# Ending a graph layer: a fixed range of nodes for the last group, its node tile made from SBUF, and three node tiles side by side

## The chip, the cores and the metric

The kernel runs on one core of one Trainium2 chip. The metric is the device time in microseconds (us) of one execution; three executions gave a median of 2001.54 us (2001.38 to 2005.58). Every row below comes from one more execution, taken by the hardware profiler: it took 2003.87 us, of which 2002.1 us lie between its first and its last instruction (its span) and 1.77 us around them.

## The reference, cut to what matters

A layer of a graph network over 12,500 nodes of 128 features and 200,000 edges, sorted by receiver (`dst`).

```python
h = relu(layernorm(x))                                         # 12500 x 128
pre = h[src] @ w1a + h[dst] @ w1b + edge_attr @ w1c + b1       # 200000 x 256
rel_effects = relu(pre) @ w2 + b2                              # 200000 x 128
agg_effects = segment_sum(rel_effects, dst)                    # 12500 x 128
out = x + relu([h, agg_effects] @ u + c1) @ u2 + c2            # 12500 x 128
```

Since the second layer of the edge network is linear, the kernel sums relu(pre) and a count over the edges of a node first (256 + 2 columns), and applies w2 and b2 to the sums: effects = sums @ w2 + count x b2.

## The kernel before, in words

**Stage 0** (some 90 us) normalises x in 25 quads of four tiles of 128 nodes, keeps the transposed features of all nodes in SBUF (`hT_all`), writes P = h @ w1a to DRAM, and turns the receivers of each group of edges into local numbers: receiver minus first receiver of the group (`count_locals`). GpSimd (POOL) makes a few constants and then fetches rows of x for five of the groups.

**The edge stage** works through 112 groups (NG) of 1792 edges, the last one the last 1792 edges of the list. The receivers of a group lie within a window of 128 nodes that starts at its first receiver. A group is seven pairs of tiles of 128 edges. For a pair POOL gathers two times 128 rows of P (L608), TensorE (PE) transposes the edge features (L1167), makes pre (L1190 to L1194, ten matmuls), and sums the pair into the window by a one-hot matrix (L1223, L1224, four matmuls). ScalarE (ACT) and VectorE (DVE) split values into a high and a low part (L755, L978; L761, L998) and make the one-hot matrices (L723, L765; L990); DVE adds the gathered rows (L967). After the seventh pair DVE adds the window's earlier sums to the new ones (L1019). SyncE (SP) stores the 128 x 258 window to `sums_dram` (L491) and, once this store has landed, loads the next window (L453), since windows overlap.

**The node stage** runs inside the edge stage. 98 node tiles (NTR) of 128 nodes follow the groups at a distance of LAG + 2 = 17: tile t is made in the steps of group t + 17, one slot per pair. SP loads its sums from DRAM (L459) and x (L467, L464 for the last one, of 84 nodes). The slots are: transpose the sums (L1131, copied by L731), times w2 (L1138), add count x b2 (L945), transpose (L1142, copied by L736), two halves of the hidden layer (L1150, L1151, relu by L742), the output (L1155, L1156), plus x (L954), store (L476, L472). All tiles share two PSUM banks, and each slot waits for the one before. Since tile 94 is beside group 111, the last, three tiles are left behind the edges: 95, 96 and 97. Tiles 96 and 97 take their sums from DRAM, after the last window has been stored.

**Order.** Each engine has a fixed order in its own code: `run` unrolls steps and puts five stretches of groups into loops (`GROUP_LOOPS`). PE, ACT and DVE step pair by pair (`edge_step`), SP group by group (`group_step`), two groups ahead for the loads. SP's queue is in order: an item that waits holds up those behind it. In step 110 SP stores window 108, loads window 109 and the sums and x of tile 93, and stores tile 92; then it begins step 111, with the loads of group 111 (L427, L431, L435 `e_in`, L439).

If any group's receivers don't fit its window, or its start lies too far from 128 nodes per group (`find_faults`), all engines take a slow general path instead (`either`).

Of the kernel before, what the change touches and what calls it, by code (L numbers as in the profile page):

```python
# [5 lines left out]
def bass_gnn_preln_layer_kernel(nc, x, src, dst, edge_attr, re_w1, re_b1, re_w2, re_b2,  # L6
# [20 lines left out]
    ALU = mybir.AluOpType  # L27
# [3 lines left out]
    L = 128  # L31
# [35 lines left out]
    NSTEP = NTR + LAG + 2  # L67
    NZ = max(NT + 1, NG + 4)

# [7 lines left out]
    with ctx:  # L77
# [29 lines left out]
        fill_col = sb("fill_col", [L, 1])  # L107
        ones = sb("ones", [L, L])
# [5 lines left out]
        x_ring = sb("x_ring", [L, RING * QUAD, D])  # L114
        x_src = sb("x_src", [L, NX * TG, D])
# [116 lines left out]
        s = type("Sems", (), {n: sem(n) for n in names})  # L232
# [14 lines left out]
        node_bank = bank[6:8]  # L247
        pre = [b[:, :].rearrange("p (t c) -> p t c", t=2) for b in pre_bank]
# [89 lines left out]
        with nc.Block() as block:  # L338

            @block.sync  # L340
            def _(sp):
# [135 lines left out]

                def group_step(g):
                    if g.within(NG):
                        load_group(g)  # L480
                    if g.back(-2).within(NG):
                        load_idx(g.back(-2))
                    if g.back(-4).within(NZ):
                        zero_tile(g.back(-4))
                    stored = g.back(2)
                    if stored.within(NG):
                        node = window(stored)
                        node_after = window(g.back(1)) if g.back(1).within(NG) else None
# [3 lines left out]
                        if g.back(1).within(NG):  # L492
                            load_window(g.back(1), node_after, [g.back(-1)])
                        elif stored.k == NG - 1:
                            sp.wait_ge(s.win_st, 16 * NG)
                    t = g.back(LAG + 2)
                    if t.within(NTR):
                        load_sums(t)
                    if t.back(1).within(NTR):
                        store_out(t.back(1))  # L500

                def windowed():
                    sp.wait_ge(s.local_st, 32)
                    sp.wait_ge(s.hT_ok, NQ)
                    sp.wait_ge(s.zeroed, 1)
                    sp.wait_ge(s.begins_in, 32)
                    for t in range(4):
                        zero_tile(Step(t))
                    run(sp, 2, lambda g: (load_window(Step(0), window(Step(0)), [Step(t) for t in range(3)]) if g.k == 1 else None, group_step(g)))
                    loops = [(a - 2, b - 2) for a, b in GROUP_LOOPS]  # L510
                    run(sp, NSTEP + 1 - 2, lambda g: group_step(g.back(-2)), 4, loops)

                def general():
# [36 lines left out]
                    run(sp, NTR + 1, node_tile, 2, [rounded(4, NTR - 1, 2)])  # L550

                either(sp, windowed, general)
                for b in range(2):
                    sp.wait_ge(o_st[b], 16 * ((NTR + 1 - b) // 2))

            @block.gpsimd
            def _(pool):
# [17 lines left out]
                pool.wait_ge(s.tail_cols, 2)  # L575
                for column, fill in ((keep_col, 0.0), (fill_col, OUTSIDE)):
                    nc.gpsimd.affine_select(out=column[:], in_=column[:], compare_op=ALU.not_equal, fill=fill, base=-(NG - 1),
                                            pattern=[[0, 1]], channel_multiplier=1).then_inc(s.tail_cols, 1)
# [69 lines left out]
            def _(act):  # L648
# [28 lines left out]
                for q in range(NQ):  # L677
# [5 lines left out]
                    if q == 4:  # L683
                        act.wait_ge(s.local_ok, 1)
                        nc.scalar.activation(spread[0:NG, :], local[0:NG, :], ACT.Abs, bias=middle[0:NG, 0:1]).then_inc(s.spread_ok, 1)
                        act.wait_ge(s.tail_cols, 4)
# [58 lines left out]
                def edge_step(u):  # L745
# [26 lines left out]
                    if g.back(LAG + 2).within(NTR):  # L772
                        node_slot(at - 1, g.back(LAG + 2))

                def windowed():
                    act.wait_ge(s.local_st, 32)
                    take_distance(Step(0))
                    q_hi(Step(0))
                    run(act, NSTEP * PAIRS, edge_step, UNROLL, EDGE_LOOPS)

# [21 lines left out]
            def _(dve):  # L802
# [136 lines left out]

                def take_effects(t):  # L940
# [16 lines left out]
                def edge_step(u):  # L957
# [11 lines left out]
                    if at == 1 and g.back(LAG + 3).within(NTR):  # L969
                        finish_tile(g.back(LAG + 3))  # L970
                    if at == 3 and g.back(LAG + 2).within(NTR):
                        take_effects(g.back(LAG + 2))
# [39 lines left out]
                    if at == 4 and g.back(1).within(NG):  # L1012

                        w = g.back(1)
                        dve.wait_ge(s.sums_ps, PAIRS * (w.i + 1))
                        dve.wait_ge(s.win_in, 16 * (w.i + 1))
                        if w.least(2):
                            dve.wait_ge(s.win_st, 16 * (w.i - 1))
                        nc.vector.tensor_tensor(win_out[:, w.k % 2, :], sums_bank[w.k % 2][:, 0:AW], win[:, :], ALU.add).then_inc(s.win_ok, 1)  # L1019

                def windowed():
                    q_lo(Step(0))
                    run(dve, NSTEP * PAIRS + 2, edge_step, UNROLL, EDGE_LOOPS)

# [52 lines left out]
            def _(pe):  # L1077
# [97 lines left out]
                def edge_step(u):  # L1175
# [24 lines left out]
                    if t.within(NTR):  # L1200
# [5 lines left out]
                    if at == 0 and t.back(1).within(NTR):  # L1206
                        node_slot(6, t.back(1))
# [18 lines left out]

                def windowed():
# [3 lines left out]
                    run(pe, NSTEP * PAIRS + 1, edge_step, UNROLL, EDGE_LOOPS)  # L1231

# [52 lines left out]
```

## Time and profile before

| | |
|---|---|
| time, median of 3 | 2001.54 us (2001.38 to 2005.58) |
| profiled execution, its time | 2003.87 us |
| its span | 2002.1 us |
| PE busy | 1915.6 us (96%) |
| DVE busy | 1753.3 us (88%) |
| ACT busy | 1520.7 us (76%) |
| POOL busy | 1490.0 us (74%), 1498 gathers of P |
| mean granted TensorE clock | 0.987 |
| DMA | 458.62 MB, mean 229 GB/s |

Busy time is the sum over an engine's instructions; the busy share of PE is nine tenths or more in most of the 40 slices of the span, and seven tenths in the last one, where the DMA queues move 95 GB/s. Matmuls are pipelined: the duration of one holds its way through the array, and the next one starts before it ends. A matmul of full float32 operands shows as two instructions (x2), a transpose as one.

### The profile page before, as it was taken

Reading aid. Unit: us, or ns where it says so; the run is one execution under the profiler, and the core shown is the slowest. Engines: PE = TensorE matmul, PEld = TensorE weight load, DVE = VectorE, ACT = ScalarE, POOL = GpSimd, SP = SyncE. Lnnn points to the kernel's source line nnn. Section 1 sums busy time; section 2 is a strip of 40 time slices with the busy share of each in tenths; the row PEclk is TensorE's granted clock in tenths of the full one; section 3 lists DMA queues with packets and bytes.
Section 4 is the critical chain, followed back from the end, with each engine's and each line's share of the span. In section 5 each row is a group of like instructions: output and inputs, shape, how many; then the busy total and the mean of one; then the engine's idle time right before and its main releaser. Section 6 shows DMA issues by size and latency. Waiting matters only on the chain.

```text
span 2002.1 us, 58505 instructions
## 1 busy us (share of the span) xinstructions
PE 1915.6 (96%) x15352; PEld 1849.0 (92%) x15352; DVE 1753.3 (88%) x4093; ACT 1520.7 (76%) x3786; POOL 1490.0 (74%) x1586
## 2 busy tenths in 40 slices
PE   5699998899999999999999999999999999999997
PEld 4589988899999998999999999999999999999996
DVE  8669988879999999799999997999999978999995
ACT  5568877678788887788887877877887777888884
POOL 7777777777777777777777777777777777777772
PEclk9989999999999999999999999999999999999997
DMA  9977777777777777777777877778788778777883
GB/s 265 300 228 228 226 239 203 205 219 234 239 233 232 233 236 227 207 237 240 239 234 233 234 230 203 235 234 233 240 238 240 226 208 234 233 234 232 239 237 95
DMA packets 274924, 458.62 MB, mean 229 GB/s; under 512 B 74770, under 2 KB 196754, under 8 KB 274818
## 3 DMA queue, kind: packets, MB, share of 16 engines
q1 hardware_dynamic: 199802, 256.19, 41.3%
q0 software_dynamic: 74144, 201.03, 35.6%
q8 instruction: 44, 0.72, 0.2%
q14 instruction: 62, 0.51, 0.1%
q10 hardware_dynamic: 872, 0.17, 0.1%
HBM read 399.05 MB, written 50.83 MB: 225 GB/s over the span
## 4 chain that ended last, share of the span: by engine, by line
PE 66%; DMA 10%; DVE 10%; issue 7%; POOL 4%; SPq 2%; ACT 2%; DVEq 0%; ACTq 0%; POOLq 0%
PE bank L1190 7%; PE bank L1194 7%; PE bank L1223 7%; PE bank L1191 7%; PE bank L1193 6%; PE bank L1192 6%; PE bank L1224 6%; PE bank L1167 6%; DMA e_in<-in_edge_attr 6%; POOL area L608 4%; DMA area<-P_dram,idx 2%; DVE bank L967 2%; PE bank L1138 2%; PE bank L1122 2%; PE bank L1155 2%
## 5 line engine op out<-in xcount | busy, mean ns | idle before, releaser
L608 POOL DMA_INDIRECT area<-P_dram,idx x1498 | 1417.6, 946 | 456.9 <-issue 408.8
L761 ACT ACTIVATE hhi<-bank 128x512 fp32r<-128x512 f32 x784 | 473.5, 604 | 298.0 <-DVE bank L967 184.4
L967 DVE TENSOR_TENSOR bank<-bank,area 128x512 f32<-128x512 f32 x749 | 518.5, 692 | 34.8 <-DMA area<-P_dram,idx 19.4
L998 DVE SCALAR_TENSOR_TENSOR hlo<-bank,hhi 128x512 fp32r<-128x512 f32 x784 | 537.8, 686 | 10.9 <-ACT hhi L761 1.6
L1190 PE MATMUL bank<-whi,ehi 128*128 128x256 f32 x1568 | 513.0, 327 | 10.8 <-DVE hlo L998 9.8
L978 DVE TENSOR_TENSOR elo<-bank,ehi 128x256 fp32r<-128x256 f32 x784 | 329.5, 420 | 145.9 <-ACT ehi L755 130.5
L1223 PE MATMUL bank<-hhi,oh 128*128 128x258 f32 x1568 | 449.0, 308 | 0.0
L1194 PE MATMUL bank<-Qlo,ohT 128*128 128x256 f32 x1568 | 441.1, 281 | 0.0
L1191 PE MATMUL bank<-wlo,ehi 128*128 128x256 f32 x1568 | 440.0, 281 | 0.0
L1192 PE MATMUL bank<-whi,elo 128*128 128x256 f32 x1568 | 439.3, 280 | 0.0
L1193 PE MATMUL bank<-Qhi,ohT 128*128 128x256 f32 x1568 | 439.1, 280 | 0.0
L1224 PE MATMUL bank<-hlo,oh 128*128 128x258 f32 x1568 | 411.8, 283 | 0.0
L723 ACT ACTIVATE dist<-row,minus_part 128x256 f32<-128x256 bf16 x784 | 393.1, 501 | 11.8 <-DMA row<-local_row_dram 11.8
L765 ACT ACTIVATE ohT<-dist,one_col 128x256 fp32r<-128x256 f32 x784 | 395.1, 504 | 0.0
L1190 PEld LDWEIGHTS bank<-whi,ehi 128*128 128x128 f32 x1568 | 296.9, 189 | 37.3 <-issue 31.9
L1167 PE MATMUL bank<-ident,e_in 128*128 128x128 f32 x1568 | 301.6, 274 | 25.6 <-DVE oh L990 12.2
L990 DVE TENSOR_TENSOR oh<-bank,col 128x256 fp32r<-128x256 f32 x751 | 311.7, 415 | 0.4
L1223 PEld LDWEIGHTS bank<-hhi,oh 128*128 128x128 f32 x1568 | 299.1, 191 | 3.1
L1191 PEld LDWEIGHTS bank<-wlo,ehi 128*128 128x128 f32 x1568 | 298.7, 191 | 1.0
L755 ACT CAST ehi<-bank 128x256 fp32r<-128x256 f32 x784 | 291.2, 371 | 9.9 <-PE bank L1196 5.1
L1224 PEld LDWEIGHTS bank<-hlo,oh 128*128 128x128 f32 x1568 | 298.4, 190 | 0.2
L1193 PEld LDWEIGHTS bank<-Qhi,ohT 128*128 128x128 f32 x1568 | 296.1, 189 | 0.0
(98 smaller groups left out, 2434.9 us busy)
## 6 DMA issues: line engine op xcount, KB each, us to landing
e_in<-in_edge_attr SPq DMA_DIRECT2D x112, 896.0 KB
row<-local_row_dram SPq DMA_DIRECT2D x112, 448.0 KB
area<-P_dram,idx POOLq DMA_INDIRECT x1498
sums_dram<-zeros SPq DMA_DIRECT2D x116, 129.0 KB
win<-sums_dram SPq DMA_DIRECT2D x112, 129.0 KB
sums_dram<-win_out SPq DMA_DIRECT2D x112, 129.0 KB
P_dram<-area SPq DMA_DIRECT2D x25, 512.0 KB, 5.2
S_in<-sums_dram SPq DMA_DIRECT2D x98, 129.0 KB
```

Source lines behind the costliest of these rows:

```text
L608: nc.gpsimd.indirect_dma_start(out=P_in[:, b, t, :], out_offset=None, in_=P_dram[:, :], in_offset=bass.IndirectOffsetOnAxis(ap=idx[:, g.k ...
L761: nc.scalar.activation(hhi[:, v.k % 2, :, 0:HID], pre[v.k % 2], ACT.Relu).then_inc(s.hi_ok, 1)
L967: nc.vector.tensor_tensor(pre[b], pre[b], P_in[:, g.k % 2, 2 * at:2 * at + 2, :], ALU.add).then_inc(s.pre_ok, 1)
L998: nc.vector.scalar_tensor_tensor(hlo[:, b, :, 0:HID], pre[b], 0.0, hhi[:, b, :, 0:HID].bitcast(f32), ALU.max, ALU.subtract).then_inc(s.lo_ ...
L1167: mm = nc.tensor.transpose(eT_bank[u.k % 2][:, t * L:(t + 1) * L], e_in[:, g.k % 2, 2 * at + t, :], ident[:, :])
L1190: nc.tensor.matmul(o, ehi[:, b, of_tile], whi[:, :], start=True, stop=False)
L1191: nc.tensor.matmul(o, ehi[:, b, of_tile], wlo[:, :], start=False, stop=False)
L1192: nc.tensor.matmul(o, elo[:, b, of_tile], whi[:, :], start=False, stop=False)
L1193: nc.tensor.matmul(o, ohT[:, b, t, :], Qhi[:, g.k % 2, :], start=False, stop=False)
L1194: mm = nc.tensor.matmul(o, ohT[:, b, t, :], Qlo[:, g.k % 2, :], start=False, stop=not from_x(g))
L1223: nc.tensor.matmul(o, oh[:, b, t, :], hhi[:, b, t, :], start=(at == 0 and t == 0), stop=False)
L1224: mm = nc.tensor.matmul(o, oh[:, b, t, :], hlo[:, b, t, :], start=False, stop=(at == PAIRS - 1 and t == 1))
```

## The change

The last group's window starts at node 12500 - 128 = 12372 (`LASTW`), whatever its first receiver is: a column `last_col` gives it to `count_locals`, and `window` gives the constant. So every node below 12372 is final when window 110 is stored. The last window is not stored any more; it stays in `win_out`. Node tiles 0 to 94 (NTN = 95) run as before. Three tiles are left to a piece of code of their own behind the edge steps: nodes 12160 to 12287 and 12288 to 12371, whose sums are loaded from DRAM behind window 110 (`end_S`), and nodes 12372 to 12499, straight from `win_out`. Each has PSUM banks of its own. Their order of instructions is written out for PE, ACT and DVE. The product with w2 is turned round, so that it comes out transposed, and b2 comes in by a third matmul with the count as a row: there is no transpose of the effects and no L945. Their x and b2 are loaded in SP's step 110 by four DMAs (`load_end`), into the ring of stage 0. Not shown below: the general path's waits, moved into it, and the bounds NTR changed to NTN.

```diff
+    ENDS = 3
+    NTN = NTR - ENDS
+    NSTEP = NTN + LAG + 2
+    LASTW = N - WIN
+        end_bank = [(bank[7], bank[6], bank[7]), (bank[0], bank[1], bank[0]), (bank[2], bank[3], bank[4])]
+        end_node = [NTN * L, (NTN + 1) * L, LASTW]
...
# SP, window(g)
+                    if g.turn is None and g.k == NG - 1:
+                        return LASTW
...
+                def load_end():
+                    sp.wait_ge(s.end_zero, 1)
+                    sp.dma_start(end_b2[L - 2:L - 1, :], re_b2.rearrange("(o n) -> o n", o=1)).then_inc(s.end_const_in, 16)
+                    for i in range(ENDS):
+                        sp.dma_start(end_x[:, i, :], x[end_node[i]:end_node[i] + L, :]).then_inc(s.end_const_in, 16)
...
# SP, group_step
-                    if stored.within(NG):
+                    if stored.within(NG - 1):
...
+                        if stored.turn is None and stored.k == NG - 2:
+                            sp.wait_ge(s.win_st, 16 * (NG - 1))
+                            for i in range(2):
+                                sp.dma_start(end_S[:, i, :], sums_dram[end_node[i]:end_node[i] + L, :]).then_inc(s.end_S_in, 16)
+                        load_window(g.back(1), node_after, [g.back(-1)])
+                    if stored.turn is None and stored.k == NG - 4:
+                        load_end()
...
+                    for i in range(ENDS):
+                        sp.wait_ge(s.end_o_ok, i + 1)
+                        sp.dma_start(out[end_node[i]:end_node[i] + end_rows[i], :], end_o[0:end_rows[i], i, :]).then_inc(s.end_st, 16)
...
# POOL
+                nc.gpsimd.memset(last_col[:], 0.0).then_inc(s.tail_cols, 1)
+                pool.wait_ge(s.tail_cols, 3)
+                for column, fill in ((keep_col, 0.0), (fill_col, OUTSIDE), (last_col, float(LASTW))):
...
# DVE, count_locals
-                    nc.vector.tensor_copy(first[0:NG, :], recv[0:NG, 0:1]).then_inc(s.first_ok, 1)
+                    dve.wait_ge(s.tail_cols, 6)
+                    nc.vector.tensor_scalar(first[0:NG, :], recv[0:NG, 0:1], keep_col[0:NG, 0:1], last_col[0:NG, 0:1],
+                                            ALU.mult, ALU.add).then_inc(s.first_ok, 1)
...
# ACT, behind the edge steps
+                def finish_end():
+                    act.wait_ge(s.end_T_ps, 1)
+                    nc.scalar.copy(end_ST[:, 0, :], end_bank[0][0][:, 0:3 * L]).then_inc(s.end_ST_act, 1)
+                    act.wait_ge(s.end_eff_ps, 1)
+                    nc.scalar.copy(end_effT[:, 0, :], end_bank[0][1][:, 0:L]).then_inc(s.end_eff_act, 1)
+                    act.wait_ge(s.end_T_ps, 3)
+                    nc.scalar.copy(end_ST[:, 2, :], end_bank[2][0][:, 0:3 * L]).then_inc(s.end_ST_act, 1)
+                    act.wait_ge(s.end_U_ps, 1)
+                    for k in range(2):
+                        nc.scalar.activation(end_Us[:, 0, k, :], end_bank[0][2 * k][:, k * L:(k + 1) * L], ACT.Relu,
+                                             bias=c1[:, k:k + 1]).then_inc(s.end_U_act, 1)
+                    act.wait_ge(s.end_eff_ps, 3)
+                    nc.scalar.copy(end_effT[:, 2, :], end_bank[2][1][:, 0:L]).then_inc(s.end_eff_act, 1)
+                    act.wait_ge(s.end_U_ps, 3)
+                    nc.scalar.activation(end_Us[:, 2, 0, :], end_bank[2][0][:, 0:L], ACT.Relu,
+                                         bias=c1[:, 0:1]).then_inc(s.end_U_act, 1)
# DVE, behind the edge steps (end_zero: a memset of end_b2 ahead of them)
+                def finish_end():
+                    dve.wait_ge(s.end_const_in, 16 * (ENDS + 1))
+                    dve.wait_ge(s.end_T_ps, 2)
+                    nc.vector.tensor_copy(end_ST[:, 1, :], end_bank[1][0][:, 0:3 * L]).then_inc(s.end_ST_dve, 1)
+                    add_window(Step(NG - 1))
+                    dve.wait_ge(s.end_eff_ps, 2)
+                    nc.vector.tensor_copy(end_effT[:, 1, :], end_bank[1][1][:, 0:L]).then_inc(s.end_eff_dve, 1)
+                    dve.wait_ge(s.end_U_ps, 2)
+                    end_relu(1, 0)
+                    end_relu(1, 1)
+                    end_add(0)
+                    dve.wait_ge(s.end_U_ps, 3)
+                    end_relu(2, 1)
+                    end_add(1)
+                    end_add(2)
# PE: the pieces for tile i
+                def end_transpose(i, S):      # 3 transposes: columns 0, 128 and 130 on of the sums
+                def end_effects(i):           # 3 matmuls: w2 (two halves) and b2, times the transposed sums
+                def U_of_h(i, k):             # 1 matmul, half k, from hT_all
+                def U_of_effects(i, k):       # 1 matmul, half k, from end_effT
+                def end_U(i):                 # the 4 matmuls of both halves
+                def end_out(i):               # 2 matmuls with u2 and one for the bias
# PE, their order
+                    run(pe, NU + 2, edge_step, UNROLL, EDGE_LOOPS)
+                    pe.wait_ge(s.oh_ok, NU - 1)
+                    pe.wait_ge(s.end_S_in, 32)
+                    for i in range(2):
+                        end_transpose(i, end_S[:, i, :])
+                    edge_step(Step(NU + 2))
+                    pe.wait_ge(s.o_ok, NTN)
+                    pe.wait_ge(s.oh_ok, NU)
+                    pe.wait_ge(s.end_const_in, 16 * (ENDS + 1))
+                    pe.wait_ge(s.end_ST_act, 1)
+                    end_effects(0)
+                    pe.wait_ge(s.end_ST_dve, 1)
+                    end_effects(1)
+                    pe.wait_ge(s.win_ok, NG)
+                    end_transpose(2, win_out[:, (NG - 1) % 2, :])
+                    pe.wait_ge(s.end_eff_act, 1)
+                    end_U(0)
+                    pe.wait_ge(s.end_eff_dve, 1)
+                    end_U(1)
+                    pe.wait_ge(s.end_ST_act, 2)
+                    end_effects(2)
+                    for k in range(2):
+                        U_of_h(2, k)
+                    pe.wait_ge(s.end_U_act, 2)
+                    end_out(0)
+                    pe.wait_ge(s.end_eff_act, 2)
+                    for k in range(2):
+                        mm = U_of_effects(2, k)
+                    mm.then_inc(s.end_U_ps, 1)
+                    pe.wait_ge(s.end_U_dve, 2)
+                    end_out(1)
+                    pe.wait_ge(s.end_U_act, 3)
+                    pe.wait_ge(s.end_U_dve, 3)
+                    end_out(2)
```

## Rows read from the trace of the kernel before

**Rows 1.** Windows: busy us of each engine, then clock, DMA share, GB/s.
```profile
1975.00:1976.00 1.00, 0.85 (x8) 0.67 (x7) 0.75 (x3) 0.58 (x2) 0.00 (x0) 1.00 0.00 0
...
1978.00:1979.00 1.00, 0.68 (x4) 0.52 (x4) 0.01 (x1) 0.14 (x2) 0.00 (x0) 1.00 0.00 0
...
1981.00:1982.00 1.00, 0.74 (x4) 0.55 (x3) 0.23 (x1) 0.00 (x0) 0.00 (x0) 0.50 0.51 135
...
1977.00:2002.10 25.10, 15.61 (x59) 11.28 (x57) 2.35 (x7) 3.75 (x11) 0.00 (x0) 0.58 0.10 28
```

**Rows 2.** Chain that ended last, in order of time: start us, us, what.
```profile
1977.58 0.44 DVE win_out L1019
...
1978.16 2.09 DMA sums_dram<-win_out
...
1980.35 2.17 DMA S_in<-sums_dram
...
1982.56 0.70 PE bank L1131 x2
...
1991.43 0.67 PE bank L1131 x2
...
1999.84 0.29 DVE o_out L954
```

**Rows 3.** Timeline: start us, us, engine, line; last sums, last store.
```profile
1976.81 0.37 PE L1223 MATMUL bank<-hhi,oh 128*128 128x258 f32 x1
...
2000.16 0.35 SPq L472 DMA_DIRECT2D out_x<-o_out  x1
```

**Rows 4.** Chain of waits inside dense PE work (last group).
```profile
1957.89 0.22 PE bank L1167 x2
...
1959.30 0.44 PE bank L1155 x4
```

**Rows 5.** Groups by line and shape from 1950 us on: busy us, mean ns.
```profile
L967 DVE TENSOR_TENSOR bank<-bank,area 128x512 f32<-128x512 f32 x12 | 8.3, 693 | 0.5 <-DMA area<-P_dram,idx 0.4
...
L761 ACT ACTIVATE hhi<-bank 128x512 fp32r<-128x512 f32 x12 | 7.2, 601 | 5.3 <-PE bank L1224 2.8 <-DVE bank L967 2.4
...
L742 ACT ACTIVATE U<-bank,c 128x128 f32<-128x128 f32 x10 | 3.7, 366 | 7.6 <-PE bank L1151 7.5
...
L731 ACT COPY ST<-bank 128x256 f32<-128x256 f32 x4 | 1.5, 372 | 5.5 <-PE bank L1131 5.5
L954 DVE TENSOR_TENSOR o_out<-bank,x_in 128x128 f32<-128x128 f32 x5 | 1.4, 287 | 15.1 <-PE bank L1156 15.1
...
L736 ACT COPY effT<-bank 128x128 f32<-128x128 f32 x4 | 1.1, 266 | 6.1 <-PE bank L1142 6.0
```

**Rows 6.** Timeline of SP's step 110 and what follows on PE.
```profile
1940.42 0.35 SPq L453 DMA_DIRECT2D win<-sums_dram  x1
1940.88 0.37 SPq L459 DMA_DIRECT2D S_in<-sums_dram  x1
...
1944.83 0.38 PE L1131 MATMUL bank<-ident,S_in 128*128 128x128 f32 x2
...
1955.36 0.44 PE L1167 MATMUL bank<-ident,e_in 128*128 128x128 f32 x2 [0.58 <-DMA e_in<-in_edge_attr]
...
1972.15 0.35 SPq L453 DMA_DIRECT2D win<-sums_dram  x1
```

**Rows 7.** SP's waits from 1930 us on: us in total, times, longest us.
```profile
SPq L453 <- DMA sums_dram<-win_out: 9.7, 3, 3.8
```

**Rows 8.** Timeline of an output group at the lower clock.
```profile
1989.63 1.22 PE L1155 MATMUL bank<-u,U 128*128 128x128 f32 x4 [0.46 <-ACT U L742]
...
1990.50 0.45 PE L1156 MATMUL bank<-biases,pick 128*128 128x128 f32 x1
```

**Rows 9.** Timelines: POOL's first fetch; DVE's first instruction of the edge stage.
```profile
4.32 1.10 POOL L584 DMA_INDIRECT x_src<-in_x,x_idx  x1 [1.66 <-DMA x_idx<-in_src]
...
102.43 0.42 DVE L938 TENSOR_TENSOR Qlo<-bank,Qhi 128x256 fp32r<-128x256 f32 x1 [11.21 <-ACT Qhi L714]
```

More of the change, by code:

```diff
@@ L114, in bass_gnn_preln_layer_kernel, with __init__, __call__ @@
         x_ring = sb("x_ring", [L, RING * QUAD, D])
+        of_ring = x_ring[:, :, :].rearrange("p t d -> p (t d)")
+        class Ring:
+            def __init__(self):
+                self.at = 0
+            def __call__(self, *shape):
+                n = 1
+                for extent in shape:
+                    n *= extent
+                a = of_ring[:, self.at:self.at + n]
+                self.at += n
+                assert self.at <= RING * QUAD * D
+                if len(shape) == 2:
+                    a = a.rearrange("p (a b) -> p a b", a=shape[0])
+                if len(shape) == 3:
+                    a = a.rearrange("p (a b c) -> p a b c", a=shape[0], b=shape[1])
+                return a
+        ring = Ring()
+        end_b2 = ring(D)
+        end_S = ring(2, AW)
+        end_x = ring(ENDS, D)
+        end_ST = ring(ENDS, 3 * L)
+        end_effT = ring(ENDS, L)
+        end_Us = ring(ENDS, 2, L)
+        end_o = ring(ENDS, D)
         x_src = sb("x_src", [L, NX * TG, D])
@@ L485, in group_step @@
                     stored = g.back(2)
-                    if stored.within(NG):
+                    if stored.within(NG - 1):
                         node = window(stored)
-                        node_after = window(g.back(1)) if g.back(1).within(NG) else None
+                        node_after = window(g.back(1))
                         sp.wait_ge(s.win_ok, stored.i + 1)
@@ L550, in general @@
                     run(sp, NTR + 1, node_tile, 2, [rounded(4, NTR - 1, 2)])
+                    for b in range(2):
+                        sp.wait_ge(o_st[b], 16 * ((NTR + 1 - b) // 2))
                 either(sp, windowed, general)
-                for b in range(2):
-                    sp.wait_ge(o_st[b], 16 * ((NTR + 1 - b) // 2))
             @block.gpsimd
@@ L778, in windowed @@
                     q_hi(Step(0))
[L779 removed]
+                    run(act, NU + 2, edge_step, UNROLL, EDGE_LOOPS)
+                    finish_end()
                 def general():
@@ L938, in q_lo, with add_window @@
                     nc.vector.tensor_tensor(Qlo[:, g.k % 2, :], node_bank[1][:, 0:HID], Qhi[:, g.k % 2, :].bitcast(f32), ALU.subtract).then_inc(s.Qlo_ok, 1)
+                def add_window(w):
+                    dve.wait_ge(s.sums_ps, PAIRS * (w.i + 1))
+                    dve.wait_ge(s.win_in, 16 * (w.i + 1))
+                    if w.least(2):
+                        dve.wait_ge(s.win_st, 16 * (w.i - 1))
+                    nc.vector.tensor_tensor(win_out[:, w.k % 2, :], sums_bank[w.k % 2][:, 0:AW], win[:, :], ALU.add).then_inc(s.win_ok, 1)
                 def take_effects(t):
@@ L968, in edge_step @@
                     g, at = u.group(PAIRS), u.k % PAIRS
-                    if at == 1 and g.back(LAG + 3).within(NTR):
+                    if at == 1 and g.back(LAG + 3).within(NTN):
                         finish_tile(g.back(LAG + 3))
-                    if at == 3 and g.back(LAG + 2).within(NTR):
+                    if at == 3 and g.back(LAG + 2).within(NTN):
                         take_effects(g.back(LAG + 2))
@@ L1011, in edge_step, with end_relu, end_add @@
                         q_lo(g.back(-1))
[L1012 to L1019, printed above, removed]
+                    if at == 4 and g.back(1).within(NG - 1):
+                        add_window(g.back(1))
+                def end_relu(i, k):
+                    nc.vector.tensor_scalar(end_Us[:, i, k, :], end_bank[i][2 * k][:, k * L:(k + 1) * L], c1[:, k:k + 1], 0.0,
+                                            ALU.add, ALU.max).then_inc(s.end_U_dve, 1)
+                def end_add(i):
+                    dve.wait_ge(s.end_o_ps, i + 1)
+                    nc.vector.tensor_tensor(end_o[:, i, :], end_bank[i][1][:, L:2 * L], end_x[:, i, :], ALU.add).then_inc(s.end_o_ok, 1)
+                def finish_end():
[13 more added lines that the diff above has]
+                    end_add(2)
                 def windowed():
+                    nc.vector.memset(end_b2[:, :], 0.0).then_inc(s.end_zero, 1)
                     q_lo(Step(0))
-                    run(dve, NSTEP * PAIRS + 2, edge_step, UNROLL, EDGE_LOOPS)
+                    run(dve, NU + 2, edge_step, UNROLL, EDGE_LOOPS)
+                    finish_end()
                 def general():
@@ L1199, in edge_step @@
                     t = g.back(LAG + 2)
-                    if t.within(NTR):
+                    if t.within(NTN):
                         if at == 2 and not t.least(1):
@@ L1205, in edge_step @@
                         node_slot(at - 1, t)
-                    if at == 0 and t.back(1).within(NTR):
+                    if at == 0 and t.back(1).within(NTN):
                         node_slot(6, t.back(1))
```

47 lines of the change are left out of this document (34 added, 13 removed).

## The prediction, made before the changed kernel ran

> **What bounds the kernel now.** I read the page first: PE is busy 96% of the span, so over the edge stage the time is set by PE's stream, which the change leaves alone. Only the last slice is loose. So I cut the end by the windows view: from 1977.0 on PE is busy 15.6 of 25.1 us at a mean granted clock of 0.58 [rows 1]. Then the chain of waits, in order of time, says what these 25 us are [rows 2]: the last window sum on DVE at 1977.58, its store (2.09), the load of tile 96's sums (2.17), one node tile from 1982.56 to 1991.43 (8.87 us), the last one from 1991.43, whose DVE sum starts at 1999.84, and an output store from 2000.16 to the end of the span at 2002.1, 1.94 us [rows 3]. In the two tiles each engine works for a fraction of a microsecond and hands over: latency, not work. The edge work itself ends with PE's last four sums, which start at 1976.81 [rows 3]; four at 0.12 us apart end their stream at 1977.3 to 1977.4.
>
> **Part 1: what goes.** Between the window sum's start (1977.58) and the last store's issue (2000.16) lie 22.58 us. The store of window 111 and the load behind it, and the two tiles in a row, all go. The window sum stays where it is: it waits for the last sums, and these for DVE's low half of the last pair, which nothing new precedes. Tile 95's slots between the last sums go, and six transposes come before the last four sums; these fit into the 0.7 us that PE spends there now waiting and on tile 95.
>
> **Part 2: what comes, by PE's stream.** Inside dense work two transposes take 0.22 us and two float32 matmuls of 128 columns (four instructions) 0.44 [rows 4]: 0.11 per instruction. A tile is now 3 transposes (0.33), effects of 3 matmuls (0.66), hidden layer of 4 matmuls (0.88), output of two matmuls and a bias of one instruction (0.55). Behind the last four sums, from 1977.38, PE runs: effects 0 and 1 (1.32) to 1978.70; the window sum is ready by 1978.02, so the transposes of tile 2 go on at once, to 1979.03; hidden 0 and 1 (1.76) to 1980.79; effects 2 (0.66) to 1981.45; two matmuls from h (0.44) to 1981.89; output 0 (0.55) to 1982.44; two matmuls from effects (0.44) to 1982.88; output 1 (0.55) to 1983.43; output 2 (0.55).
>
> Does a handover stop this stream? Copies by shape [rows 5]: ACT takes 0.372 for 128x256 from PSUM and 0.601 for 128x512, so 0.49 for the 384 columns; DVE 0.287 for 128 and 0.693 for 512, so 0.56; ACT 0.266 for a copy and 0.366 for a relu of 128. I followed each:
> - Tile 0's transposes end about 1976.1, ACT's copy 1976.6, before 1977.38. Tile 1's copy on DVE fits between the low half (ends 1976.74) and the window sum: done 1977.3, so the window sum isn't moved. Bound: 0 to 0.2.
> - Tile 2's transposes are out at 1979.2, ACT's copy at 1979.7; PE wants it at 1980.79. Tile 0's relus (2 x 0.37) end at 1980.8, wanted at 1981.89.
> - The last link is the tight one: hidden 2 done at about 1983.05 (0.17 behind the stream), ACT and DVE take half each (0.37 and 0.29), so output 2 starts at 1983.45, not 1983.43, and its stream ends at 1984.0. Result 0.15 later, DVE's sum 0.29, handover: SP's store is issued at 1984.5. With 1.94 us behind it, as now, the span ends at **1986.45**.
> Nine waits stand in this stream, each of them met beforehand by this count; if each cost 0.15 after all, that is 1.4 more, the upper end of this term. Below, nothing can undercut the 6.6 us of stream by more than some tenths.
>
> **Part 3: the loads behind window 110.** SP puts the two sums ahead of the window load that stands at 1972.15 [rows 6]; issues are 0.46 apart (1940.42 to 1940.88), so the window load goes 0.93 later, to 1973.1. Today three loads go out from 1972.15 on, and in 1975.0 to 1976.0 the DMA share is 0.00 [rows 1], so all have landed by 1975.0. The new ones move 387 KB instead of 322: landed by about 1975.3. PE wants the sums at 1975.6, DVE the window at 1977.5. Cost 0, at worst 0.3.
>
> **Part 4: four DMAs more in SP's step 110.** This is the cost I believe in. They stand between the window load (1940.42) and the load of tile 93's sums (1940.88), which moves by 4 x 0.46 = 1.84 to 1942.72. PE's transposes of tile 93 are at 1944.83 [rows 6], and all matmuls are queued behind them. How long does such a load take? 2.17 us when the queues are quiet [rows 2]; in this part of the kernel SP waited 9.7 us in three waits for the store of the same size, 3.2 each, 3.8 at most [rows 7]. At 3.2 it lands at 1945.92: PE stalls 1.1 us (0.1 to 1.7). The loads of group 111 behind it don't move, since tile 92's store in front of them waits for DVE until 1943.6. So PE arrives later at the place where it now waits 0.58 us for `e_in` [rows 6], and gets that back: net **+0.5** (0 to 1.1; to 2.4 if the three loads of x take their time ahead of it on the same queue). POOL doesn't wait for PE here.
>
> **Part 5: at nothing.** POOL's memset and select: its first fetch waits 1.66 us for a DMA [rows 9], two column instructions fit in. DVE's `first` is one small instruction for another. The memset of end_b2 falls into DVE's 11.21 us of waiting before the edge stage [rows 9]. Without that cover each costs under 0.3 us. The last three stores are issued as results come; only the last shows.
>
> **Sum.** Span 1986.45 + 0.5 = 1986.95, against 2002.1: 15.15 us less. The profiled execution would be 2003.87 - 15.15 = 1988.7; the median of the runs was 2001.54, and from there it is **1986.4 us**. A difference under 0.2% (4 us) could not be told from none.
>
> **Clock, and a rule against the change.** The row of 1978 to 1979 shows clock 1.00 with PE at 0.68; it is 0.50 in 1981 to 1982, after four loose microseconds [rows 1]. My stream has no hole above 0.2 us between 1975.5 and 1984.0, so I keep 2.4 GHz for all of it. The Trainium skill ("TensorE: Matmul & The Clock Gate", Part 4: PE-mode transpose) says that transposes don't count as busy for the clock in the way other matmuls do. By that rule the new end, with its nine transposes, would look looser than its busy time; they are 1.0 of some 8.5 us, and no row here has PE on transposes alone.
>
> **Rivals.**
> *A: the clock falls all the same*, to 1.2 GHz at about 1981, as now. At that level instructions start 0.22 apart: from 1989.63 to 1990.50 for four [rows 8]. Of the stream some 3.0 us are left at 1981.0; they double, and latencies add 0.3: span 1990.2, time **1989.7**. For it: the clock fell there, and the instructions of 128 columns are light beside those of the edges. Against it: PE was loose ahead of the fall, and will not be. If the fall came as early as 1977.4, all 6.6 us double: 1993.3.
> *B: tile 93's sums come later*, behind the three loads of x, and the stall is 3.0 us, net 2.4: time **1988.3**. For it: one queue, in order. Against it: these loads are half the size and go out 0.46 apart.
> *C, the other side: the general path is taken.* Place: `find_faults`; price: 1563 edge tiles one after another, each with at least a load and an add to DRAM, by 2.17 and 2.09 over **6,600 us**; it decides from a receiver outside the last 128 nodes, or a start over 1920 nodes below 128 x 111 = 14208. The drawn receivers of the last group run from 12387 to 12499, within 12372 to 12499, and 12372 is 1836 below: both hold, the second by 84 nodes. This is also the case that the change doesn't do what it says.
> *D: the loops get slower*: 88 groups in 44 turns, whose instructions are the same. Slower than before only if each turn lost over 0.34 us.
>
> **Chances.** Forecast 0.66 (its own range 1984.8 to 1988), A 0.15, B 0.13, C 0.01, D 0.03, of which 0.02 end slower and 0.01 near no change; 0.02 for a wait in the new end that I don't see, of several microseconds, 0.01 of it near no change. Range **1984.6 to 1990.4**: forecast and B, and most of A. Faster 0.95, same 0.02, slower 0.03.
>
> **What would show it.** The last window sum at 1977.6 to 1979, and the last store's issue 7 us (6.9) behind it: 9 or more says waits or the clock. Clock 1.00 to the last output, else A. An idle time of 0.3 to 1.7 us ahead of tile 93's transposes, put down to S_in, and none or less for `e_in` behind it. PE with over 90% busy between the last sums and output 1. I am wrong if a wait in the new end holds PE over 0.5 us, or if the last window sum itself has moved by over 2 us.

## The result, and the profile after

The first comparison put the changed kernel at 1990.71 us (median of four executions, 1989.2 to 1991.77) against 2003.45 us (2001.38 to 2005.58) for the kernel before: ratio 0.9936, 95% interval 0.9923 to 0.9948, 12.7 us less. Two more sets gave 0.9934 (0.9921 to 0.9947) and 0.9939 (0.9926 to 0.9952). The forecast was 1986.4 us in 1984.6 to 1990.4: the direction held, the size did not; the median lies just outside the range.

The profiled execution took 1989.2 us with a span of 1987.4, at a mean clock of 0.992. Its chain of waits (start us, us, what) shows the new end:

```profile
1977.45 0.39 PE bank L1332
...
1978.20 1.34 PE bank L1343 x12
1979.53 0.33 PE bank L1338 x3
...
1983.77 0.45 PE bank L1363 x4
...
1984.28 0.03 issue
1984.30 0.68 PE bank L1363 x4
...
1985.09 0.29 DVE x_ring L1110
```

Where the chain of before went from DVE to a store, a load, and twice through a node tile, handed from PE to ACT or DVE and back at every step [rows 2], it now stays on PE from the last sums to the last output. L1343 are the effects, L1338 the transposes, L1363 the output; twelve instructions in 1.34 us are the 0.11 of [rows 4]. The windows view of the same kernel (busy us of each engine, then clock, DMA share, GB/s) answers to [rows 1]:

```profile
1978.00:1979.00 1.00, 1.00 (x11) 1.00 (x10) 0.43 (x1) 0.10 (x1) 0.00 (x0) 1.00 0.06 16
...
1983.00:1984.00 1.00, 1.00 (x12) 1.00 (x11) 0.48 (x2) 0.19 (x1) 0.00 (x0) 1.00 0.00 0
...
1977.00:1987.40 10.40, 7.70 (x66) 7.32 (x64) 3.41 (x10) 2.32 (x7) 0.00 (x0) 1.00 0.08 23
```

From 1977 us on 10.4 us are left, at clock 1.00, where there were 25.1 at 0.58. The distance of the two spans, 14.7 us, is made up of 15.4 at the end and 0.65 the other way, by which the last window sum came later; the rest is the last store. In the timeline the last window sum starts at 1978.23 (before 1977.58) and the last output sum at 1985.09 (before 1999.84):

```profile
1978.23 0.43 DVE L1027 TENSOR_TENSOR win_out<-bank,win 128x258 f32<-128x258 f32 x1 [0.38 <-PE bank L1333]
...
1985.09 0.29 DVE L1110 TENSOR_TENSOR x_ring<-bank,x_ring 128x128 f32<-128x128 f32 x1 [0.48 <-PE bank L1364]
```

I call the distance of these two starts the end: 22.26 us before, 6.86 after. It is the yardstick of what follows, since it does not depend on where an execution's edge stage happens to finish: in the nine profiled executions that have this end (the changed kernel, and variants in which only loads are placed otherwise) it was 6.85 or 6.86 every time, while their spans went from 1986.9 to 2144.1.

### The profile page after: what moved, and what is told of

It reads as the page before. It is cut to its first block, busy times and chain, and to the rows that moved or that the text cites. A ratio compares the mean times of both kernels' runs of the same rounds, so it can differ in the third digit from the quotient of the medians.

```text
span 1987.4 us, 58480 instructions
## 1 busy us (share of the span) xinstructions
PE 1911.9 (96%) x15358; PEld 1852.2 (93%) x15358; DVE 1756.0 (88%) x4096; ACT 1521.5 (77%) x3781; POOL 1489.3 (75%) x1588
## 4 chain that ended last, share of the span: by engine, by line
PE 69%; DMA 10%; DVE 8%; issue 5%; POOL 4%; SPq 2%; ACT 1%; DVEq 0%; POOLq 0%; ACTq 0%
PE bank L1299 8%; PE bank L1332 7%; PE bank L1302 7%; PE bank L1300 7%; PE bank L1303 7%; PE bank L1301 7%; PE bank L1333 7%; PE bank L1276 6%; DMA e_in<-in_edge_attr 6%; POOL area L669 4%; PE bank L1231 2%; PE bank L1260 2%; PE bank L1264 2%; PE bank L1259 2%; PE bank L1247 2%
## 5 line engine op out<-in xcount | busy, mean ns | idle before, releaser
L1276 PE MATMUL bank<-ident,e_in 128*128 128x128 f32 x1568 | 301.4, 274 | 25.3 <-DMA e_in<-in_edge_attr 14.1
L1303 PEld LDWEIGHTS bank<-Qlo,ohT 128*128 128x128 f32 x1568 | 298.9, 191 | 0.0
```

What stands on the lines that cost most here:

```text
L1276: mm = nc.tensor.transpose(eT_bank[u.k % 2][:, t * L:(t + 1) * L], e_in[:, g.k % 2, 2 * at + t, :], ident[:, :])
L1303: mm = nc.tensor.matmul(o, ohT[:, b, t, :], Qlo[:, g.k % 2, :], start=False, stop=not from_x(g))
```

## Experiments

**1. The same kernel again**, with two readings of why it was slower than forecast.

> The changed kernel once more, in five rounds with the kernel before. Two readings of the time that was 4.3 us above the forecast. Theory S (scatter): the end is as forecast (in its profiled execution the last store was issued 7.2 us behind the last window sum), and what differs is where the edge stage happens to end; the median of three from which I subtracted (2001.54) was a low draw. Then five more rounds give 2002.5 to 2005 before and 1988 to 1991 after, a difference of 13 to 16 us. Rival L (loads): the four DMAs in SP's step 110 cost some 2 us in most executions, not the 0.5 of my sum: then the difference stays at 12.5 to 13.5 us, and the kernel with early loads is faster than this one by about 2 us.

Measured: 1991.82 us against 2004.18, ratio 0.9934, 12.4 us less, just under what either reading gave. Its profiled execution, at 1996.76 us, showed what that of the result had not. SP's queue (start us, us) and then PE in step 110:

```profile
1946.63 0.31 SPq L525 DMA_DIRECT2D x_ring<-in_L_gnn_re_b  x1
1946.99 1.30 SPq L527 DMA_DIRECT2D x_ring<-in_x  x3
1948.76 0.32 SPq L504 DMA_DIRECT2D S_in<-sums_dram  x1
...
1951.97 0.44 PE L1240 MATMUL bank<-ident,S_in 128*128 128x128 f32 x2 [1.85 <-DMA S_in<-sums_dram]
```

The sums of tile 93 are issued behind the four new loads and land 3.2 us later; PE stands for 1.85 us. That is Part 4's mechanism, at a price above my bound of 1.7. The windows of the same execution show a second price behind it:

```profile
1950.00:1951.00 1.00, 0.12 (x2) 0.00 (x0) 0.84 (x2) 0.20 (x1) 0.69 (x2) 1.00 0.85 215
1951.00:1952.00 1.00, 0.03 (x1) 0.03 (x1) 0.00 (x0) 0.00 (x0) 0.69 (x2) 1.00 0.91 279
1952.00:1953.00 1.00, 1.00 (x7) 1.00 (x8) 0.00 (x0) 0.55 (x2) 0.69 (x2) 0.78 1.22 165
1953.00:1954.00 1.00, 1.00 (x7) 1.00 (x6) 0.87 (x3) 0.94 (x3) 0.83 (x1) 0.50 0.35 87
...
1956.00:1957.00 1.00, 1.00 (x11) 1.00 (x10) 1.00 (x4) 0.21 (x2) 0.69 (x2) 1.00 1.06 394
```

PE has next to nothing in 1950 to 1952; the clock is at 1.2 GHz from about 1952.5 to 1956, and PE makes seven instructions in a microsecond where it makes eleven. PE had started again at 1951.97, and the clock fell half a microsecond later. From the store of window 108 to that of window 109 this execution took 19.79 us; the kernel before took 16.14 (SP's queue, this execution and then before):

```profile
1941.94 0.35 SPq L542 DMA_DIRECT2D sums_dram<-win_out  x1
...
1961.73 0.35 SPq L542 DMA_DIRECT2D sums_dram<-win_out  x1
```

```profile
1936.85 0.35 SPq L491 DMA_DIRECT2D sums_dram<-win_out  x1
...
1952.99 0.35 SPq L491 DMA_DIRECT2D sums_dram<-win_out  x1
```

**2. The four loads in step 3.**

```diff
-                    if stored.turn is None and stored.k == NG - 4:
-                        load_end()
...
# SP, group_step, at the end of the step
+                    if stored.turn is None and stored.k == 1:
+                        load_end()
```

> The changed kernel with the four DMAs for x and b2 of the last tiles issued in SP's step 3, behind its last item, not in step 110. Theory S: no difference to the changed kernel, under 0.5 us, and no idle time ahead of tile 93's transposes (L1240) in either. Rival L: 1.5 to 2.5 us faster than the changed kernel in the mean of the rounds.

Measured: 1989.22 us (1987.99 to 1989.78), ratio 0.9924 (0.9912 to 0.9936), no wait at L1240. The lead over the changed kernel was 2.6 us here, as the reading by the loads had it.

**3. The changed kernel, the loads behind tile 93's, and the loads in step 3, side by side.**

> The changed kernel again, beside the three below on one chip. Theory L (the four loads in step 110 cost a stall of 1.5 to 1.9 us ahead of tile 93's transposes in most executions, and sometimes a clock of 1.2 GHz behind it): median 1991 to 1992.5, the widest spread of the four, and its profiled execution shows L1240 waiting for the sums of tile 93. Theory S (only scatter of the edge stage): all of the first three within 0.7 us of one another.

> The changed kernel with the same four DMAs in the same step 110, but behind the loads of tile 93 and ahead of tile 92's store, where SP waits for DVE today. Theory L: no wait of L1240 for its sums, as fast as early loads: 1.5 to 2.6 us faster than the changed kernel. Rival (the four DMAs hurt through the bytes they move or by delaying the loads of group 111): they hurt here too, under 0.7 us faster.

```diff
                     if t.within(NTN):
                         load_sums(t)
+                    if stored.turn is None and stored.k == NG - 4:
+                        load_end()
```

> The kernel with the four DMAs in step 3 once more. Theory L: median again 1988.7 to 1989.8, about 2 us under the changed kernel, spread under 3 us. Theory S: its lead of 2.6 us was chance and shrinks below 0.7.

Measured on this chip, where the kernel before took 2009.37 us: changed 0.9939 (0.9926 to 0.9952), loads behind 0.9926 (0.9913 to 0.9939), loads early 0.9936 (0.9924 to 0.9948). By the medians the loads behind led the changed kernel by 2.5 us and the early loads by 0.7, so the early loads did not repeat their lead. The mechanism did show: L1240 waited in the first, and in neither of the others. One row of the changed kernel's timeline and one of the version with the loads behind:

```profile
1948.96 0.44 PE L1240 MATMUL bank<-ident,S_in 128*128 128x128 f32 x2 [1.48 <-DMA S_in<-sums_dram]
```

```profile
1947.92 0.38 PE L1240 MATMUL bank<-ident,S_in 128*128 128x128 f32 x2
```

**4. The dose: the same bytes in seven DMAs.**

```diff
# SP, load_end (the two waits for these loads, raised to match, are left out)
-                        sp.dma_start(end_x[:, i, :], x[end_node[i]:end_node[i] + L, :]).then_inc(s.end_const_in, 16)
+                        for h in (0, L // 2):
+                            sp.dma_start(end_x[h:h + L // 2, i, :],
+                                         x[end_node[i] + h:end_node[i] + h + L // 2, :]).then_inc(s.end_const_in, 16)
```

> The changed kernel with each of the three loads of x in step 110 cut into two of 64 rows: the same bytes, seven DMAs, not four, ahead of tile 93's sums. Theory L by issue time: the load of the sums is issued 3 x 0.45 = 1.3 us later than in the changed kernel, so PE's wait ahead of tile 93's transposes (L1240) is 2.8 to 3.2 us, not 1.5 to 1.9. If it is the bytes, the wait stays at 1.5 to 1.9. A wait of 3 us in dense work should bring the clock to 1.2 GHz for some microseconds behind it, as 1.85 us did in one of four profiled executions.

Measured: ratio 0.9961 (0.9948 to 0.9975); its interval begins where those of the changed kernel's first two sets end. Timeline of SP and PE, then windows:

```profile
1947.17 3.96 SPq L528 DMA_DIRECT2D x_ring<-in_x  x6
1951.26 0.51 SPq L504 DMA_DIRECT2D S_in<-sums_dram  x1
...
1953.83 0.69 PE L1242 MATMUL bank<-ident,S_in 128*128 128x128 f32 x2 [2.69 <-DMA S_in<-sums_dram]
```

```profile
1954.00:1955.00 1.00, 1.00 (x6) 1.00 (x6) 0.00 (x0) 0.44 (x2) 0.69 (x2) 0.50 0.76 202
...
1958.00:1959.00 1.00, 1.00 (x6) 1.00 (x6) 0.85 (x2) 0.37 (x1) 0.70 (x2) 0.50 0.94 352
```

The wait grew to 2.69 us (2.8 to 3.2 expected; 1.5 to 1.85 with four DMAs) with no byte more, so it is the issuing in one queue that delays the sums: six half loads took 3.96 us to issue, three whole ones 1.30. Behind it the clock was down for about six microseconds, and the step from store to store took 21.84 us.

**5. The loads behind, once more.**

> The version with the four loads behind those of tile 93 in step 110, once more, as the candidate that beats both kernels: ratio to the kernel before 0.9920 to 0.9930, and no wait of L1240 for its sums. If its lead over the changed kernel (0.9936 in three sets) was chance, 0.9933 or more.

Measured: 0.9935 (0.9921 to 0.9948), no wait at L1240. The lead did not repeat in the time here either. What the profiled executions say about step 110, over all kernels (distance of the stores of windows 108 and 109):

| kernel, loads in step 110 ahead of tile 93's | wait at tile 93 | store to store |
|---|---|---|
| before (no such loads) | 0 | 16.14 |
| changed, result | 0 | 16.48 |
| changed, experiment 1 | 1.85 | 19.79 |
| changed, experiment 3 | 1.48 | 18.90 |
| serial (6) | 1.54 | 18.09 |
| from DRAM (7), twice | 1.78, 1.67 | 18.15, 18.07 |
| serial and from DRAM (8) | 1.80 | 18.19 |
| seven DMAs (4) | 2.69 | 21.84 |
| **loads elsewhere** | | |
| early, twice | 0, 0 | 16.19, 16.44 |
| behind, twice | 0, 0 | 16.28, 16.18 |

With the four loads ahead, six of seven executions waited, and the mean step is 18.2 us; without, none of four, and 16.3: two microseconds. Of these 0.1 is not the loads' doing: in the changed kernel of experiment 3 PE also waited 0.97 us for `e_in` in this step, at 1941.07, before the first of them was issued. In the execution of the result the sums landed just when PE came to them; the chain that ended last passes over this load:

```profile
1943.52 2.39 DMA S_in<-sums_dram
```

The kernel before has its wait of 0.58 us for `e_in` in the step that follows [rows 6], and none of the eleven has. Over both steps, from the store of window 108 to that of window 110, it took 31.91 us; the seven take 33.45 in the mean and the four 31.48. So the place of the loads costs 2.0 us, and against the one profiled execution of before 1.5 are left.

On whole executions that is a tenth of a per cent, within what these sets can tell: the three ratios of the changed kernel have a mean of 0.9936, the four with the loads elsewhere 0.9930, and all their intervals overlap. The three medians taken beside the changed kernel are 2.6, 2.5 and 0.7 us below it, all on the same side. So the stall is shown in the profile; that a kernel without it is faster in the median is likely, and not shown.

**6. The last three tiles one after another.**

```diff
# PE, order behind the last sums (waits left out; ACT and DVE in the same order)
-  effects 0, effects 1, transposes 2, hidden 0, hidden 1, effects 2, h part 2, output 0, effects part 2, output 1, output 2
+  effects 0, hidden 0, output 0, effects 1, hidden 1, output 1, transposes 2, effects 2, hidden 2, output 2
```

> The changed kernel with its last three tiles one after another: the same instructions, the transposes of the first two still ahead of the last sums, but then effects, hidden layer and output of tile 0, of tile 1, and the transposes and all the rest of tile 2. Theory: PE idles at each handover (copy 0.27 and 0.2 of latency, two relus 0.6 and 0.2, three times, and the copy of the sums for tile 2). At 2.4 GHz the last store is issued 11.5 us behind the last window sum against 7.2, so the span is 4.3 us longer. PE is then busy about 60% of the stretch, as it was when the clock fell in the kernel before, so I expect the clock at 1.2 GHz from some 4 us behind the last sums on, and 6 to 8 us more in all. Rival (tiles side by side bring little, the source in SBUF brings nearly all): under 2 us more.

Measured: 1996.08 us, ratio 0.9962 (0.9948 to 0.9976), 4.3 us above the changed kernel of the same set. The end is 12.06 us long, 5.2 more than side by side (timeline, DVE):

```profile
1985.04 0.43 DVE L1027 TENSOR_TENSOR win_out<-bank,win 128x258 f32<-128x258 f32 x1 [0.37 <-PE bank L1333]
...
1997.10 0.29 DVE L1110 TENSOR_TENSOR x_ring<-bank,x_ring 128x128 f32<-128x128 f32 x1 [0.93 <-PE bank L1364]
```

The step count was right but for 0.9 us. The clock was not: I had expected it to fall, and it stayed at 1.00, with PE at 0.56 to 0.82 of each two microseconds (windows of the same kernel):

```profile
1989.40:1991.40 2.00, 1.16 (x8) 0.97 (x8) 0.72 (x3) 0.00 (x0) 0.00 (x0) 1.00 0.11 33
1991.40:1993.40 2.00, 1.20 (x9) 0.96 (x9) 0.47 (x2) 0.48 (x1) 0.00 (x0) 1.00 0.00 0
```

**7. The third tile's sums through DRAM**, the first two tiles run to their end first.

```diff
+                    sp.wait_ge(s.win_ok, NG)
+                    sp.dma_start(sums_dram[LASTW:LASTW + L, :], win_out[:, (NG - 1) % 2, :]).then_inc(s.win_st, 16)
+                    sp.wait_ge(s.win_st, 16 * NG)
+                    sp.dma_start(end_S2[:, :], sums_dram[LASTW:LASTW + L, :]).then_inc(s.end_S_in, 16)
...
-                    end_transpose(2, win_out[:, (NG - 1) % 2, :])
+                    end_transpose(2, end_S2)
```

> The changed kernel with the third tile's sums taken through DRAM as before: the last window is stored, and loaded again when the store has landed. The first two tiles run to their end first, then the third. Theory: store 2.1, load 2.2 and handovers end 4.4 us behind the window sum, when PE has some 0.9 us of nothing; then the third tile alone needs 4.1 us. The span is 2 us longer at full clock, up to 3.5 if the clock falls. Rival (the store and load are the bulk of the gain): over 4.3 us longer.

> The version whose third tile comes through DRAM, once more: in its profiled execution the last store was issued 9.4 us behind the last window sum, 2.2 more than in the changed kernel, but its median was 5 us above. If that was the stall of step 110 and the scatter of the edge stage, the interval here overlaps one that is 2.2 us above the changed kernel's (ratio 0.9936 + 0.0011), and the profile shows 9.4 again at clock 1.00. If the clock falls in the end in some executions, the profile may show 10 us or more and a clock of 0.50.

Measured: ratios 0.9960 (0.9947 to 0.9973) and 0.9952 (0.9937 to 0.9967); the end 9.04 and 9.02 us, 2.2 more than from SBUF, at clock 1.00 (timeline of the first):

```profile
1980.83 0.42 DVE L1032 TENSOR_TENSOR win_out<-bank,win 128x258 f32<-128x258 f32 x1 [0.38 <-PE bank L1338]
1981.29 0.34 SPq L568 DMA_DIRECT2D sums_dram<-win_out  x1
...
1983.36 0.34 SPq L570 DMA_DIRECT2D x_ring<-sums_dram  x1
...
1989.87 0.29 DVE L1115 TENSOR_TENSOR x_ring<-bank,x_ring 128x128 f32<-128x128 f32 x1 [0.93 <-PE bank L1369]
```

The medians stood further above the changed kernel than 2.2 us in the first set; 0.9947, which 2.2 us would give, is at the edge of the first interval and inside the second. I found nothing in the two profiles that would explain more. The order of the pieces is another here too, the one that suits a late third tile, so 2.2 us is the price of the way through DRAM in its own best order.

**8. Both: one after another, and the third tile through DRAM.**

> The serial version with the third tile's sums through DRAM too. Store, load and handovers take 4.6 us behind the window sum; the first two tiles, one after another, take 7.8. So the way through DRAM is hidden: the last store is issued 12.4 us behind the last window sum, as in the serial version, and the two parts of the change aren't additive. Rival (each part brings its own): 2.2 us more than the serial version.

Measured: ratio 0.9972 (0.9962 to 0.9982), and an end of 12.05 us: the 2.2 us of the way through DRAM are gone behind the first two tiles, as expected (timeline):

```profile
1981.50 0.43 DVE L1032 TENSOR_TENSOR win_out<-bank,win 128x258 f32<-128x258 f32 x1 [0.38 <-PE bank L1338]
...
1993.55 0.29 DVE L1115 TENSOR_TENSOR x_ring<-bank,x_ring 128x128 f32<-128x128 f32 x1 [0.93 <-PE bank L1369]
```

So the 15.4 us of the end fall into steps, in this order: 22.26 to 12.05 by the fixed range, by which two tiles no longer wait for the last window, by the new form of the effects and by a clock that stays up (10.2 for all four, whose shares no run separates); 12.05 to 9.03 by running side by side (3.0); 9.03 to 6.86 by the source in SBUF (2.2). Taken in the other order SBUF brings nothing, and side by side brings all 5.2. These are lengths in the profile; in the ratios of whole executions the intervals of the three variants overlap.

**9. Edge features first in every step of SP**, with the early loads.

```diff
# load_group (each load with the waits that free its buffer)
+  e_in (896 KB)
   hTw (64 KB)
   row
-  e_in
```

> A version meant to be faster than both: the four DMAs in step 3, and in every step of SP the group's edge features (e_in) are loaded before the window's node features and the row of local numbers, so their DMA is issued some 1.2 us earlier. PE waits 9 to 14 us in all for e_in in the profiled executions, some ten to seventeen times, up to 5 us. If half of these waits come from the issue, 4 to 7 us less than with early loads alone. Rival: POOL's gathers set the pace over the long stretch (its 1498 gathers stand 1.25 us apart nearly without a break), and what PE doesn't wait for here it waits for there: under 1.5 us less.

Measured: 2144.19 us, ratio 1.0678 (1.0662 to 1.0694): 7% slower than before, which neither reading had. PE's waits (us in total, times, longest) name what took the place, and the timeline one case of it:

```profile
PE bank L1231 <- DMA hTw<-hT_all: 144.9, 93, 14.2
```

```profile
1317.02 0.34 SPq L472 DMA_DIRECT2D e_in<-in_edge_attr  x1
1317.57 0.52 SPq L476 DMA_DIRECT2D hTw<-hT_all  x1
...
1322.99 0.67 PE L1231 MATMUL bank<-w1b,hTw 128*128 128x256 f32 x2 [1.32 <-DMA hTw<-hT_all]
```

The same two lines in the changed kernel's execution of the result, without a wait:

```profile
1314.48 0.52 SPq L472 DMA_DIRECT2D hTw<-hT_all  x1
...
1318.64 0.60 PE L1231 MATMUL bank<-w1b,hTw 128*128 128x256 f32 x2
```

The waits for e_in are gone from that list, and the small load of node features, which PE needs sooner, now stands behind 896 KB in the same queue: issued at 1317.57, used at 1322.99, 5.4 us where 4.2 were enough ahead of `e_in`. PE waits for it in 93 places, 144.9 us in all; the span is 157.2 us longer than that of the second execution with early loads (1986.9). The wait that frees `e_in`'s buffer now also stands ahead of the small load; in the profile SP stands idle at it once, for 15.3 us.

## Why the prediction missed

**What bounds the kernel, Parts 1 and 2: right.** The end had been worked out at 6.57 us from the last window sum's start to the last output sum's; it was 6.86. The whole difference is at its tail: output 2 started 0.2 later than counted, and its result took 0.1 longer. The last window sum came at 1978.23, within the 2 us I had allowed. Eight of the nine waits stopped the stream by 0.06 us or less; the ninth, for the relus ahead of output 2, is the 0.2. Ahead of the last sums PE stood 0.32. The forecast for the profiled execution was 1988.7 us, and it took 1989.2; that is partly luck, since this is the execution in which Part 4 cost nothing, and its last window sum came 0.65 us later than before for no cause that I know.

**Part 3: right.** The transposes of the first two tiles followed the sums of the pair before without a wait, and the window sum waited for PE, not for its load.

**Part 4: the term that failed, in size.** It said a stall of 1.1 us, of which 0.58 comes back at the wait for e_in; net 0.5. The mechanism was right: issues in one queue delay the sums of tile 93. The landing time was about right too (3.2 us assumed; in the six executions that waited, PE started 2.9 to 3.5 us behind the issue; 2.4 in the one that didn't). What was wrong: the stall is 1.5 to 1.85 us in six of seven executions. The window store that it all starts from lands later in these six: from its issue to the load behind it SP took 3.9 to 4.8 us, where the rows of before had 3.57. And from that load to the issue of the sums there are 2.53 us or so with the four DMAs and 0.46 without, 2.07 more where I added 1.84. Once of the six the clock fell behind the stall, which I had not priced at all. That the loads of group 111 stay where they are was wrong in the six as well: tile 92's store, in front of them, went out 7.3 to 8.3 us behind the window store, 6.76 before. Counted as the prediction counts, against the two steps of before, the term is 1.5 us, not 0.5. That leaves 14.1 us of the 15.15.

**The place that I subtracted from: wrong by about 2 us.** I took the saving from one profiled execution (2003.87), and subtracted it from the median of three executions (2001.54). With a fourth the median of the same kernel was 2003.45, and in the later sets 2004.18, 2009.37 and 2003.56. Its executions lie over 8 us apart on one chip. Of the 4.3 us between forecast and result 1.9 are this. The other 2.4 are a saving that was smaller than forecast, 12.7 for 15.15: 1.0 by Part 4 and 0.3 by the tail of the end, as the profiles have it; where the remaining 1.1 went no run shows, and they are within the interval of the ratio. As a ratio the forecast said 0.9924 and, with Part 4 at 1.5 us, 0.9930; the three sets gave 0.9934 to 0.9939, whose intervals hold 0.9930 all three, and 0.9924 in two. Both errors went the same way, and the range, made of the terms of the sum alone, had no room for either.

**Part 5: right as far as it can be seen.** The first store of a window came at 136.13 us, 1.2 earlier than before, and at 137.74 in experiment 1, 0.4 later; a loss at the start is not to be seen.

**The rivals.** A did not happen: the clock stood at 1.00 up to the last output. The Trainium skill ("TensorE: Matmul & The Clock Gate", Part 4: PE-mode transpose) says that transposes do not count as busy in the way other matmuls do; with nine of them in the end, about 1.0 of some 8.5 us, the trace shows no fall, and these are too few to test the rule. B came near in its number only: the step cost 1.5 to 2.0 us net where it said 2.4. Its mechanism, sums that land later because the three loads of x take their time ahead of them, is not what the runs show: the landing took what I had assumed, and the issue came late. C and D did not happen: the windowed code ran, and over the long stretch the windows' stores came between 1.6 us earlier and 3.0 us later than before in the execution of the result.

## What to carry to other kernels

Before a load is put into a queue, look at what stands behind it there and when that is wanted: four DMAs for something needed 35 us later cost two microseconds in the profile because one urgent load stood behind them. Behind that load, where the issuing engine waits anyway, they cost nothing that the profile shows. When a stall in dense matmul work is priced, the clock behind it belongs to the price: it fell behind two of the seven stalls seen here. And a saving worked out from one execution should be told as a ratio, with the scatter of the kernel before in the range.

## What I had not expected of the hardware

- An idle time of 1.85 us in dense PE work was followed, in one of the two profiled executions of the changed kernel that waited at tile 93, by some 3.5 us at 1.2 GHz; 1.48 us in the other was not. Nor were 1.54, 1.78, 1.67 and 1.80 us in the variants; 2.69 us was followed by about six microseconds of it. So stalls of nearly the same length, 1.80 and 1.85 us, came out differently.
- PE busy for 0.56 to 0.82 of the time over 12 us kept 2.4 GHz (serial version). The end of the kernel before lost it just before 1981, after 0.68, 0.59 and 0.54 of three microseconds (the first is in [rows 1]; windows of before). What told them apart I leave open.

```profile
1979.00:1980.00 1.00, 0.59 (x4) 0.52 (x4) 0.00 (x0) 0.36 (x1) 0.00 (x0) 1.00 0.39 132
1980.00:1981.00 1.00, 0.54 (x5) 0.42 (x3) 0.00 (x0) 0.37 (x1) 0.00 (x0) 0.90 0.00 0
```

- Cutting three DMAs into six halves of the same bytes made their issue take 3.96 us, not 1.30: 0.66 for each half, 0.43 for each whole.
